# Converting the feed-forward weights to float right after the second unit's row maxima

## What was changed

The step `as_float` leaves the head of `ffn_weights`, at the end of `rest(1)`, and is added nearer the head of `rest(1)`: behind the split of unit 1's maxima and the store of them, ahead of `project(3, 0)`, the values and `project(3, 1)`. On VectorE the seven conversions now stand ahead of the low parts of both projections. No instruction is added or removed, and the order on the other engines is as it was.

```diff
@@ rest(self, w) @@
         if w == 0:
             self.add("load_ffn_weights")
+        if w == 1:
+            self.add("as_float")
         if part == 0:
             if has_ffn:
                 self.transposed("x1", ffn)
@@ ffn_weights(self) @@
     def ffn_weights(self):
-        self.add("as_float")
         for which, tiles, parts in ((0, 2, 6), (1, 2, 6), (2, 6, 2)):
             for c in range(tiles):
                 for r0 in range(0, parts, 4):
```

## The program it belongs to

```python
x = L0_attn_x                                     # (32, 512, 256) f32
x = _layernorm(x + _L0_attn_ref(x, Wqkv, Wout))   # 16 heads of 16, ALiBi slopes, causal softmax
# _L0_ffn_ref: w_gate, w_up (768, 256) and w_down (256, 768) are int32, scaled by 1/127
gate = jnp.einsum('bsd,hd->bsh', x, wg)
up = jnp.einsum('bsd,hd->bsh', x, wu)
h = jax.nn.silu(gate) * up
x = _layernorm(x + jnp.einsum('bsh,dh->bsd', h, wd))
```

## Where the time went without the edit

| What | Value |
|---|---|
| median of 3 runs | 1971.15 us (1970.11 to 1975.21) |
| profiled execution, own time | 1973.31 us |
| profiled execution, span | 1971.6 us |
| mean granted TensorE clock | 0.987 |
| TensorE matmul (PE) busy | 1890.7 us, 96% |
| VectorE (DVE) busy | 1497.8 us, 76% |
| ScalarE (ACT) busy | 1209.4 us, 61% |
| GpSimd (POOL) busy | 1094.1 us, 55% |
| chain that ended last | PE 84%, DVE 9%, ACT 3% |

### Profiler output for the unedited kernel

One profiled execution on the slowest core, in us unless ns is written; L12 is line 12 of the kernel. 1 busy time (PEld: TensorE's weight loads), 2 busy tenths in 40 slices (PEclk: granted clock), 3 DMA queues, 4 the chain that ended last, 5 costly groups with the idle time before them and its releaser, 6 DMA issues.

```text
span 1971.6 us, 46915 instructions
## 1 busy us (share of the span) xinstructions
PE 1890.7 (96%) x18468; PEld 1456.6 (74%) x18468; DVE 1497.8 (76%) x2521; ACT 1209.4 (61%) x1999; POOL 1094.1 (55%) x2052
## 2 busy tenths in 40 slices
PE   5889999999999999999999999999999999999987
PEld 4556877777777777777777787787787787787666
DVE  5667787777787777778777878777878777778745
ACT  1665666666666666666666666666666666666653
POOL 0234655555665565565555565555565555566666
PEclk7999999999999999999999999999999999999998
DMA  5454554554544444445445445445454445454321
GB/s 207 148 194 148 173 158 139 165 162 142 164 159 148 158 159 155 157 154 161 151 154 163 148 159 166 143 152 174 138 173 156 143 162 163 145 169 148 110 70 36
DMA packets 164860, 299.29 MB, mean 152 GB/s; under 512 B 33920, under 2 KB 84864, under 8 KB 152064
## 3 DMA queue, kind: packets, MB, share of 16 engines
q1 hardware_dynamic: 164448, 295.24, 45.9%
q10 hardware_dynamic: 192, 1.05, 0.2%
HBM read 175.64 MB, written 119.54 MB: 150 GB/s over the span
## 4 chain that ended last, share of the span: by engine, by line
PE 84%; DVE 9%; ACT 3%; DMA 1%; POOL 1%; issue 1%; SPq 1%; POOLq 0%; DVEq 0%; ACTq 0%
PE pair L574 80%; PE pair L577 5%; DVE row_max L881 4%; DVE row_max L884 4%; ACT probs L802 2%; DVE row_max L886 0%; SPq L515 0%; DMA q_rows<-max_lo 0%; DMA probs<-L_attn_Wqkv 0%; DMA attn<-pv_bounce 0%; DMA recips<-recip_bounce 0%; DVE staged_lo L869 0%; POOL attn L1015 0%; ACT staged_hi L782 0%; POOL probs L1000 0%
## 5 line engine op out<-in xcount | busy, mean ns | idle before, releaser
L802 ACT ACTIVATE probs<-pair 128x1024 f32<-128x1024 f32 x640 | 620.7, 1029 | 324.4 <-PE pair L574 323.8
L1000 POOL TENSOR_SCALAR_AFFINE_SELECT probs<-probs 128x256 f32<-128x256 f32 (+1 forms) x896 | 381.8, 442 | 639.6 <-ACT probs L802 623.7
L1007 POOL TENSOR_TENSOR h_lo<-h_fulls,h_hi 128x256 fp32r<-128x256 f32 x384 | 276.4, 743 | 110.2 <-ACT h_hi L834 108.7
L574 PE MATMUL pair<-probs,v_ones 128*32 128x512 f32 (+3 forms) x4096 | 331.5, 442 | 2.9 <-ACT probs L802 1.4
L574 PE MATMUL pair<-q_rows,k_rows 64*128 64x512 f32 (+3 forms) x2048 | 316.1, 366 | 10.5 <-DMA q_rows<-max_lo 2.6
L884 DVE TENSOR_REDUCE row_max<-pair 128x2 f32<-128x1024 f32 x256 | 312.5, 1221 | 14.2 <-PE pair L574 11.0
L574 PE MATMUL pair<-k_rows,q_rows 63*128 63x512 f32 (+3 forms) x2048 | 298.3, 347 | 22.6 <-DVE row_max L884 15.0
L886 DVE TENSOR_REDUCE row_max<-pair 128x8 f32<-128x1024 f32 x256 | 311.9, 1218 | 0.0
L574 PEld LDWEIGHTS pair<-k_rows,q_rows 63*128 63x128 f32 x2048 | 165.9, 186 | 170.1 <-DVE row_max L884 80.4
L881 DVE TENSOR_REDUCE row_max<-pair 128x4 f32<-128x1024 f32 x128 | 156.7, 1224 | 123.6 <-PE pair L574 123.6
L826 ACT ACTIVATE h_fulls<-pair 128x256 f32<-128x256 f32 x384 | 145.1, 378 | 124.7 <-PE pair L574 120.6
(11 more groups left out here) (89 smaller groups left out, 3363.8 us busy)
## 6 DMA issues: line engine op xcount, KB each, us to landing
q_rows<-bounce SPq DMA_DIRECT2D x192, 256.0 KB
k_rows<-bounce SPq DMA_DIRECT2D x192, 256.0 KB
bounce<-staged_hi SPq DMA_DIRECT2D x128, 256.0 KB, 2.5
bounce<-staged_lo SPq DMA_DIRECT2D x128, 256.0 KB, 2.9
pv_bounce<-pv_t SPq DMA_DIRECT2D x128, 256.0 KB, 2.0
x_sb<-L_attn_x SPq DMA_DIRECT2D x32, 512.0 KB, 4.0
attn<-pv_bounce SPq DMA_DIRECT2D x64, 256.0 KB
recips<-recip_bounce SPq DMA_DIRECT2D x64, 256.0 KB
```

The source lines that it names most:

```text
L574: return tensor.matmul(o, lhs, rhs, start=start, stop=stop, skip_group_check=True, **kw)
L802: scalar.activation(probs[g][:, tile, :, :], pair[:, :, :], ACT.Exp, scale=scale).then_inc(s_exp, 1)
L1000: made = pool.affine_select(out=diagonal, in_=diagonal, compare_op=ALU.is_ge, fill=0.0, base=0, pattern=[[0, diagonal.shape[1]], [1, P]], ...
L1007: pool.tensor_tensor(h_lo[:, m, :], h_full[(n_split_h[step] - 1) % H_BUFFERS][:, :], h_hi[:, m, :].bitcast(F32), ALU.subtract).then_inc(s_ ...
```

## A guess before measuring

Between 67 and 85 us nothing was throughput-bound: TensorE waited for VectorE's conversions. Without the wait, ScalarE's copies limit, ending 5.7 us earlier; with half-clock risk, gain 4 to 6, likeliest 5.3 us: 1965.8 us, 8 in 10 between 1962.5 and 1969.8.

## Timing with the edit

Run time stayed within half a per cent, down by 0.42%.

| | before | changed |
|---|---|---|
| median | 1972.93 us (7 runs, 1970.11 to 1977.68) | 1964.17 us (7 runs, 1962.97 to 1965.42) |
| ratio, 95% interval | 1 | 0.9958 [0.9948, 0.9968] |
| profiled execution, span | 1971.6 us | 1963.7 us |
| mean granted clock | 0.987 | 0.988 |

What follows compares the result with a forecast made beforehand.

Steps and rivals of the forecast that it cites:

- Where the conversions go: On VectorE, conversions of about 3 us move into 3.53 us of idle time; first low part slips to 71.3, second stays.
- The wait: On TensorE before the weights' transposes: 4.29 us waiting for VectorE's last conversion; transposes could start about 4.3 us earlier.
- The clock in the transposes: TensorE's granted clock, 0.50 after the wait for most of the transposes, was expected to stay high without the wait.
- ScalarE's copies as the limit: Fourteen copies behind the transposes need about 5.4 us from 73.5, ending near 78.9 instead of 84.62, 5.7 us earlier.
- Half clock on attention(2) instead: TensorE, lightly loaded during ScalarE's copies, may run attention(2) at half clock; a 4 us stretch costs up to 2 us.
- strongest way to a slower kernel: Four more half-clock stretches in later TensorE-bound attention stages, 2 us each, giving about 1974 us; slower by over 0.3%: 0.06.

## Afterwards

### Why the prediction was right, and which terms were off

The forecast was 1965.8 us, 5.3 us of gain, with 1962.5 to 1969.8 as the range; measured were 1964.17 us and a ratio of 0.9958 [0.9948, 0.9968]. The mechanism was right, and the gain was put too low: 4 to 6 us were named, and it was 8.8 us by the medians, 8.3 us by the ratio (6.3 to 10.3). That the time still came near the forecast is in part luck. It was counted from 1971.15 us, the median of 3 runs of the kernel before, and 7 runs gave 1972.93; counted from there the forecast would have been 1967.6 us. A gain of over 0.3%, which came, had been held less likely (0.40) than one within it (0.54).

**The main cause.** TensorE's wait of 4.29 us for VectorE's conversions of the weights to float, ahead of the weights' transposes, is gone, and with it the half clock that followed it. The traces show it from the end of unit 1's row maxima to the end of unit 2's (a unit is eight heads of one sequence), the stretch in which the transposes lie. It took 32.5 us before and 25.9 us with the change, in both traces of it, so 6.6 us are gained there. With the conversions at their old place and the wait filled with unused matmuls it took 30.3 us, so the clock is worth 2.2 us net, and the wait itself the other 4.5. With the conversions at their old place and the wait cut to 2.01 us, by waiting for each converted piece, it took 28.1 us. The whole times are too noisy to confirm this split: their ratios were 0.9986 with the wait filled and 0.9987 with it cut.

**Where the conversions go.** It was said that they fit in VectorE's idle time ahead of the second projection's low part (the part of the split result that VectorE writes), that the first projection's low part would slip to 71.3 us, and that this costs nothing since the spread, the store of both to DRAM, waits for the second. They did: 71.15 us, and the second at 73.31 against 73.25. Placed between the two low parts, so that none slips, the conversions gained 6.4 us by unit 2's maxima. So the slip cost nothing that the traces show, and it isn't needed either.

**The wait.** It was put at 4.3 us; the transposes started 4.4 us earlier, at 72.48.

**The clock in the transposes.** It was said to stay high, and it did: 1.00 where it had been 0.50, and 14 transposes in 1.69 instead of 3.25 us.

**ScalarE's copies as the limit: the right mechanism, a term mis-sized.** After the transposes ScalarE's fourteen copies were to be what the attention stage behind them, attention(2), waits for. They were put at 5.4 us from 73.5, ending near 78.9, for a lead of 5.7 us. They took 4.8 us from 73.17 and ended at 78.0, and attention(2)'s first exponential began 6.7 us earlier than before. So beyond the wait of 4.3 us the forecast had 1.4 us for the clock, before its deduction, where the filled wait measured 2.2. The copies were also miscounted, as eight wide and six narrow ones; they are four wide (128x512) and ten narrow (128x256). The error in the time was to add up four rows of 0.87 us, each of one wide and one narrow copy, and one of 1.90. Copies that follow at once overlap: four of them, two such pairs, lasted 1.63 to 1.68 us, and the next began 1.5 us after the first. The copies did limit: attention(2) gave back 0.6 of the 7.2 us by which its first scores came earlier.

**Half clock on attention(2) instead: it didn't come.** TensorE was expected to be lightly loaded during the copies, and to have the half clock in attention(2) for it. A deduction of 0.4 us, from 5.7 to 5.3, was made for it. The clock in attention(2) was 1.00 in all the traces in which the wait was filled, shortened or gone.

**The last 1.6 us were not foreseen.** In the traces the lead grows from 6.6 to 8.2 us between units 2 and 3, where the kernel before ran at half clock around 108 us and the changed one didn't. The forecast used that stretch only as a price for risks. Four more such stretches were its strongest way to a slower kernel, and none came in the two traces of the changed kernel. Other runs say that the 1.6 us aren't a firm part of the change: such a stretch stood around 102, 105, 109, 125, 128 or 154 us in kernels of nearly the same schedule, and nowhere in the one with the wait of 4.29 us filled, whose conversions stood at their old place. With matmuls filling the wait ahead of the one around 108 us that one was gone, one at 154 us had come, and the median stayed (ratio 0.9999). A second set of runs of the changed kernel gave a ratio of 0.9964 [0.9950, 0.9978], 7.7 us by the medians; lowest run against lowest run it was 6.5 us there and 7.1 us in the first set. So about 6.6 us are shown, by the traces, to come from the wait and its clock. Whether the last 1 to 2 us come from fewer later stretches because of the change, or from which executions were drawn, stays open: both traces of the changed kernel had none between 60 and 1870 us, and both of the variant with the conversions between the low parts had some, but the executions traced differ: the variant's were the second longest of eight and the longest of nine, the changed kernel's the longest of seven and the second shortest of six. The medians of the two kernels on the same chip differ by only 0.7 us.

### What to carry to other kernels

Price a wait of TensorE with the clock behind it: read the granted clock in the window after the wait and count the work done at half clock as part of its cost, here 2.2 us net on top of 4.5. A wait that can't be removed may be worth shortening, or filling. Look for the idle time of the engine that is waited for, further up in its own order, and check which consumer of the work that slips waits last anyway. Compare a gain of a few microseconds by a ruler inside the trace, from one repeated step to the next, since start-up and later clock stretches move the whole time by as much as the change does.

### What the runs showed of the hardware

- A wait did not set the clock by its length alone. Behind 4.29 us the clock was 0.50; behind 2.01 us, ahead of the same transposes, it stayed at 1.00; behind 1.71 us it stayed at 1.00 and behind 1.65 us it fell to 0.50, in one execution, at the head of two attention stages. Behind a wait of 1.39 us for a low part, at one and the same step near 150 us, it fell in the traces of three kernels and stayed at 1.00 in four traces of three others.
- The same kernel differs from execution to execution, and the mean clock with it. Of 29 runs of the kernel before, the lowest six took 1969.86 to 1971.3 us at a mean clock of 0.988 to 0.989, the highest six 1973.57 to 1975.41 us at 0.985 to 0.986.
- The same transfer of the row maxima released TensorE after a wait of 1.48 us in one kernel and of 2.79 us in another, issued at 96.43 and at 96.39 us.
